# One transpose into 16 rows of 128 in place of four into 4 rows of 512, for the negated maxima of an attention kernel

## The chip, the cores and the metric

One NeuronCore of one Trainium2 chip runs the whole program. The metric is the device time in microseconds of one execution, the median of three. Engines are named as in the profile: PE (TensorE matmul; PEld is its weight load), DVE (VectorE), ACT (ScalarE), POOL (GpSimd), SP (SyncE, which issues nearly all DMAs; SPq is its queue).

## What is computed

The kernel is a pre-norm cross-attention block with a residual. Two batches of 512 query tokens and 1024 context tokens, hidden size 1024, 32 heads of 32; keys and values are both the raw context.

```
x   = (hidden - mean) * rsqrt(var + eps) * ln_gamma + ln_beta
Q   = split_heads(x @ Wq.T);  K = V = split_heads(ctx)
scores = Q @ K.T * 32**-0.5;  scores = where(mask, scores, -inf)
out = hidden + merge_heads(softmax(scores) @ V) @ Wout.T
```

All inputs and outputs are float32.

## The kernel before

**Steps.** The attention part runs in 16 steps: 8 groups of 4 heads (128 hidden columns) times 2 batches. A step works on 4 heads, 512 queries and 1024 keys. It is cut into 8 slots (`tt`), one for each tile of 128 keys. In a slot PE makes the scores of the four heads (`scores`, L903, into the two PSUM banks `SX`), ACT exponentiates them (`exps`, L587, into `PR`), PE multiplies the previous slot's probabilities with the values (`values`, L919, into `PV`), and the row sums are gathered partly by POOL adds (L470), partly by PE (`sum_probs`, L909). The scores of a slot come in two pairs: heads 0 and 1, then heads 2 and 3. The score of head h goes to bank h % 2, so its matmul waits (L902) until the exponential two scores earlier has been taken from that bank.

**Split operands.** To multiply at full precision with fast matmuls, keys and queries are held as a high and a low part, stacked on partitions: rows 0 to 95 of `KS` and `QS` hold the parts of one head, row 96 (`MASK`) the mask, and rows 97 and 98 (`BIAS`) the high and the low part of minus the row maximum on the query side, with ones on the key side. So the score matmul itself subtracts the maximum.

**Maxima.** The maximum of each query row is found one step ahead. For step n + 1 there are 16 items (4 heads times `ST` = 4 tiles of 128 queries): PE computes 128 queries by 1024 keys into one of two PSUM buffers `MX` (`max_item`, L883, two matmuls), and DVE reduces it to one negated column of `mx` (`maximum`, L703). Then the bias item turns these 16 columns into rows: PE transposes (`bias_item`, L889), ACT copies the result as the high part `BTh` (`bias_high`, L548), DVE subtracts to get the low part `BTl` (`bias_low`, L709), and SP sends each with one DMA into rows 97 and 98 of `QS` (`bias_rows`, L333 and L334). The first score matmul of the next step waits for both DMAs (`bias_in`, L901). Column order before is query tile times 4 plus head, so that four transposes, each of a window of 128 columns that starts 4 columns further, put tile st of all four heads on rows 0 to 3 at columns st * 128. The windows make `mx` 140 columns wide per step parity; PE computes all 128 output rows each time.

**Order.** The order of the work is written out by hand in the tables `FIRST_STEP` (step 0) and `STEP`. In a slot PE does scores 0 and 1, the values of the slot before, the first list of items, scores 2 and 3, the first item of the second list, sums, the rest of the second list. In `STEP` slot 5 ends with the last two maxima items of step n + 1; slot 6 has the first maxima item of step n + 2 and then the bias item behind scores 2 and 3; slot 7 has maxima items 1, 2 and 3 of step n + 2. All these items take the two `MX` buffers in turn; an item waits (L991, `mx_freed`) until DVE has emptied the buffer two items earlier. ACT takes `bias_high` behind the exponentials of scores 2 and 3 of its slot. DVE takes its items in the order of the table, and runs the three parts of `invert_sums` at slots 2, 5 and 7 (the last one, L725, falls right behind `bias_low`). Steps 1 to 12 run in a loop of four unrolled steps, three times; steps 13, 14 and 15 are written out. Step 14 has the bias item alone in slot 6, and two transposes of output weights (L895) in slot 7. The bias item of step 0 stands in the projection phase ahead of the steps, between L846 projections.

Of the kernel before, what the change touches and what calls it, by code (L numbers as in the profile page):

```python
# [22 lines left out]
F32 = mybir.dt.float32  # L23
F32R = mybir.dt.float32r
BF16 = mybir.dt.bfloat16
U8 = mybir.dt.uint8
ALU = mybir.AluOpType
ACT = mybir.ActivationFunctionType

BATCH, S, HID = 2, 512, 1024  # L30
T = 1024
HD = 32
P = 128
HPG = P // HD
# [6 lines left out]
ST = S // P  # L41
# [15 lines left out]
M_ITEMS = HPG * ST  # L57
# [50 lines left out]
def is_first(n):  # L108

    return isinstance(n, int) and n == 0  # L110
# [51 lines left out]
def build(nc, x, ctx, mask, wq, wout, gamma, beta, out):  # L162
    def sb(name, shape, dt):
        return nc.alloc_sbuf_tensor(name, shape, dt)


    ident = sb("ident", [P, P], F32)
# [35 lines left out]
    rsum = sb("rsum", [P, S], F32)  # L203
    rcol = sb("rcol", [P, S // DVE_T], F32)
    warm = sb("warm", [P, 1], F32)
    BTh = sb("BTh", [HPG, S], F32R)
    BTl = sb("BTl", [HPG, S], F32R)


    mx = sb("mx", [P, 2, (ST - 1) * HPG + P], F32)  # L210
    onesrow = QA[0:2, STEPS - 8:STEPS - 4, :]
    maskadd = QA[0:BATCH, STEPS - 4:STEPS - 2, :].rearrange("p n s -> p (n s)")
    maskrow = rsum[0:BATCH, 0:T // 4].bitcast(U8)
# [15 lines left out]
    MX = [nc.alloc_psum_tensor(f"MX{i}", [P, T], F32) for i in range(2)]  # L229
# [19 lines left out]
    m_ready, mx_freed, bt_ready, bt_hi, bt_lo = (  # L249
        sem("m_ready"), sem("mx_freed"), sem("bt_ready"), sem("bt_hi"), sem("bt_lo"))  # L250
# [26 lines left out]
    with nc.Block() as block:  # L277
# [212 lines left out]
        def _(act):  # L490
# [53 lines left out]
            def bias_high(n, par):  # L544
                act.wait_ge(bt_ready, n + 1)
                if not is_first(n):
                    act.wait_ge(bias_in, 32 * n)
                nc.scalar.activation(BTh[:, :], MX[par][0:HPG, 0:S], ACT.Copy).then_inc(bt_hi, 1)  # L548

            act.sem_inc(q_copied, 2)  # L550
            act.wait_ge(keys_in, STACKED)
# [12 lines left out]
            for g in range(2, GROUPS):  # L564
                if g + 1 < GROUPS:
                    act.wait_ge(q_done, BATCH * g)
                    wt_high(g + 1)
                else:
                    bias_high(0, BUFFER["bias", 0])
                    act.wait_ge(q_done, BATCH * g)  # L570
                    nc.scalar.activation(warm[:, :], cols[:, 0:1], ACT.Exp)
                    key_high(1, BUFFER["keys", 1])
                for b in range(BATCH):
                    q_copy(BATCH * g + b, BATCH * g + b)
# [20 lines left out]
            def high_and_bias(n, items, at):  # L595
                for kind, a, i in items:
                    if kind == "keys":
                        key_high(n + a, at % 2)
                    if kind == "bias":
                        bias_high(n + a, at % 2)  # L600
                    at += 1
                return at
# [19 lines left out]
        def _(dve):  # L622
# [74 lines left out]

            def maximum(n, u, i, par):

                h, st = divmod(i, ST)  # L700
                c = st * HPG + h
                dve.wait_ge(m_ready, M_ITEMS * n + i + 1)
                nc.vector.tensor_reduce(mx[:, u % 2, c:c + 1], MX[par][:, :], mybir.AxisListType.X, ALU.max,  # L703
                                        negate=True).then_inc(mx_freed, 1)

            def bias_low(n, par):

                dve.wait_ge(bt_hi, n + 1)
                nc.vector.tensor_tensor(BTl[:, :], MX[par][0:HPG, 0:S], BTh[:, :].bitcast(F32), ALU.subtract).then_inc(bt_lo, 1)  # L709
                dve.wait_ge(bt_lo, n + 1)  # L710
                dve.sem_inc(mx_freed, 1)

# [18 lines left out]
            for g in range(1, GROUPS):  # L731
                for item in WITH_GROUP[g]:
                    if item[0] == "wq":
                        w_low(item[1])
                    if item[0] == "max":
                        maximum(0, 0, item[1], BUFFER[item])
                if g == GROUPS - 4:
                    split_queries(1)
            bias_low(0, BUFFER["bias", 0])
            key_low(1, BUFFER["keys", 1])  # L740

# [9 lines left out]
            def step(n, u, items, at, sums_at=SUMS_AT, first=False):  # L751
                for tt in range(TT):
                    if tt in sums_at and not first:
                        invert_sums(n - 1, sums_at.index(tt))
                    for kind, a, i in items[tt][0] + items[tt][1]:
                        if kind == "keys":
                            if a == 2:
                                split_queries(n + a)
                            key_low(n + a, at % 2)
                        if kind == "bias":  # L760
                            bias_low(n + a, at % 2)
                        if kind == "wout":
                            wout_parts(i, at % 2)
                        if kind == "max":
                            maximum(n + a, u + a, i, at % 2)
                        at += 1
# [44 lines left out]
        def _(pe):  # L811
# [73 lines left out]
                ins.then_inc(m_ready, 1)  # L885

            def bias_item(n, u, par):
                for st in range(ST):
                    ins = nc.tensor.transpose(MX[par][:, st * P:(st + 1) * P], mx[:, u % 2, st * HPG:st * HPG + P], ident[:, :])  # L889
                ins.then_inc(bt_ready, 1)  # L890

            def wout_item(o, par):
                pe.wait_ge(wo_in[o % 2], 16 * (o // 2 + 1))
# [46 lines left out]
            def before_step_0(at):  # L940

                kind, i = ORDER[at]
                old, o = ORDER[at - 2]
                if old == "wq":
                    pe.wait_ge(wt_lo, o + 1)
                elif old == "keys":
                    pe.wait_ge(mx_freed, 1)
                elif old == "max":
                    pe.wait_ge(mx_freed, 1 + o + 1)
                if kind == "wq":  # L950
                    wt_transposes(i)
                elif kind == "max":
                    max_item(0, 0, i, at % 2)
                elif kind == "keys":
                    keys_item(i, i, at % 2, 1)
                else:
                    pe.wait_ge(mx_freed, 1 + M_ITEMS)
                    bias_item(0, 0, at % 2)
# [25 lines left out]
            def step(n, u, items, at, loads, freed, first=False):  # L984

                last_kind = None
                for tt in range(TT):
                    def mx_item(kind, a, i):
                        nonlocal at, freed, last_kind

                        pe.wait_ge(mx_freed, freed - (kind != "bias" or last_kind != ("max", M_ITEMS - 1)))  # L991
                        if kind == "keys":
                            keys_item(n + a, u + a, at % 2, loads)
                        elif kind == "bias":
                            bias_item(n + a, u + a, at % 2)
                        elif kind == "wout":
                            wout_item(i, at % 2)
                        else:
                            if first and i == 0:
                                pe.wait_ge(rows_in[a], LATER_ROWS)  # L1000
                            max_item(n + a, u + a, i, at % 2)
                        at += 1
                        freed = freed + 1
                        last_kind = (kind, i)
# [83 lines left out]
```

## Time and profile before

| | |
|---|---|
| runs | 741.23 us median of 3 (739.92 to 744.85) |
| profiled execution | 742.85 us, of which the span from first to last instruction is 741.0 |
| PE busy | 692.4 us (93%), 3585 matmuls |
| DVE busy | 484.0 us (65%) |
| ACT busy | 350.1 us (47%) |
| POOL busy | 391.7 us (53%) |
| mean granted clock of PE | 0.984 |
| SP queue (q1) | 67.64 MB, 33.2% of 16 DMA engines |

Busy time of PE counts modelled ends of pipelined matmuls, so 93% says that PE is seldom without work, not that every matmul on it sets the time. What sets the end is read from the chain of waits, and what a single instruction is worth from the timeline around it. Times of the trace are counted from the start of the span; "idle" in brackets is the time that the engine stood still before the instruction, with what ended it.

### The profile page before, as it was taken

To read this page: it belongs to the slowest core of one execution; us is meant where nothing else is said; L and a number is where in the kernel's file an instruction comes from. 1 tells how busy PE (TensorE), PEld (TensorE's weight loads), DVE (VectorE), ACT (ScalarE), POOL (GpSimd) and SP (SyncE) were. 2 spreads that over 40 slices of the span, in tenths; PEclk is the share of its full clock that TensorE was granted. 3 is DMA by queue.
4 is the path that set the end of the run, shared out by engine and by line. 5 is a ranking of instruction groups with operands and counts; after the bars stand their busy time and mean duration, and the time that the engine had idled before them with its cause. 6 is when DMAs were issued, how large, how long until landed. Compare 5 with 4: busy or idle time off the path is not lost.

```text
span 741.0 us, 10854 instructions
## 1 busy us (share of the span) xinstructions
PE 692.4 (93%) x3585; PEld 397.8 (54%) x3585; DVE 484.0 (65%) x496; ACT 350.1 (47%) x613; POOL 391.7 (53%) x106
## 2 busy tenths in 40 slices
PE   2789999878999999999999999999999999699998
PEld 2578788533444454444444444444444444378886
DVE  6762442057687878878788788887888677723231
ACT  3741112334565666656666566665665666300000
POOL 1000000047396797877978779688796798800000
PEclk9999999879999999999999999999999999999999
DMA  9620100515516235253351532515425104031331
GB/s 345 169 71 29 58 0 1 128 39 128 124 42 151 64 96 129 59 128 72 85 142 43 128 82 77 152 33 127 101 58 128 57 1 144 29 113 64 107 113 57
DMA packets 39518, 68.10 MB, mean 92 GB/s; under 512 B 5284, under 2 KB 21798, under 8 KB 39470
## 3 DMA queue, kind: packets, MB, share of 16 engines
q1 hardware_dynamic: 39444, 67.64, 33.2%
q8 instruction: 17, 0.28, 0.1%
q14 instruction: 21, 0.17, 0.1%
q10 hardware_dynamic: 36, 0.01, 0.0%
HBM read 25.18 MB, written 4.19 MB: 40 GB/s over the span
## 4 chain that ended last, share of the span: by engine, by line
PE 84%; DVE 6%; SPq 3%; DMA 2%; ACT 2%; issue 1%; POOL 1%; ACTq 0%; POOLq 0%; DVEq 0%
PE SX L903 18%; PE MX L883 17%; PE PV L919 16%; PE MX L1047 12%; PE SM L909 6%; PE PV L846 5%; PE SM L846 4%; DVE mx L703 2%; PE MX L823 2%; POOL acc L470 1%; PE MX L895 1%; PE SX L838 1%; DMA PR<-in_x 1%; PE MX L889 1%; ACT PR L504 1%
## 5 line engine op out<-in xcount | busy, mean ns | idle before, releaser
L703 DVE TENSOR_REDUCE mx<-MX 128x1 f32<-128x1024 f32 x256 | 303.1, 1220 | 139.6 <-PE MX L883 139.3
L587 ACT ACTIVATE PR<-SX 128x512 f32<-128x512 f32 x512 | 277.4, 594 | 187.4 <-PE SX L903 187.3
L470 POOL TENSOR_TENSOR acc<-acc,PR 128x2048 f32<-128x2048 f32 x64 | 293.5, 4586 | 31.9 <-ACT PR L587 25.4
L470 POOL TENSOR_TENSOR acc<-PR 128x2048 f32<-128x2048 f32 x16 | 73.3, 4580 | 222.0 <-ACT PR L587 143.5
L903 PE MATMUL SX<-R 99*128 99x512 f32 x512 | 180.1, 431 | 2.3 <-ACT PR L587 1.5
L883 PE MATMUL MX<-R 97*128 97x512 f32 x512 | 164.0, 417 | 17.0 <-DVE mx L703 7.2
L903 PEld LDWEIGHTS SX<-R 99*128 99x128 f32 x512 | 88.4, 189 | 112.2 <-ACT PR L587 91.8
L883 PEld LDWEIGHTS MX<-R 97*128 97x128 f32 x512 | 89.2, 189 | 105.1 <-DVE mx L703 63.3
L919 PE MATMUL PV<-PR,C 128*32 128x512 f32 x1024 | 138.7, 614 | 0.1
L1047 PE MATMUL MX<-R 128*128 128x512 f32 x192 | 46.8, 404 | 5.6 <-DVE R L782 5.6
L791 DVE TENSOR_TENSOR PR<-PR,MX 128x512 f32<-128x512 f32 x16 | 11.0, 688 | 58.5 <-PE MX L1047 56.9
L1047 PEld LDWEIGHTS MX<-R 128*128 128x128 f32 x192 | 37.5, 197 | 15.2 <-issue 7.3
L919 PEld LDWEIGHTS PV<-PR,C 128*32 128x32 f32 x1024 | 20.2, 108 | 39.2 <-issue 38.9
L1047 PE MATMUL MX<-R,KTh 128*128 128x512 f32 x128 | 40.1, 389 | 0.0
L909 PE MATMUL SM<-PR,ones 128*32 128x512 f32 x256 | 34.1, 604 | 0.0
L458 POOL TENSOR_TENSOR QA<-QA,rsum 128x512 f32 (+1 forms) x16 | 22.7, 1419 | 12.9 <-DVE rsum L725 12.9
L1047 PEld LDWEIGHTS MX<-R,KTh 128*128 128x128 f32 x128 | 24.0, 188 | 5.0
L542 ACT ACTIVATE QA<-SM 128x512 f32<-128x512 f32 x8 | 4.8, 598 | 44.8 <-PE SM L846 44.8
L846 PE MATMUL PV<-R 128*128 128x512 f32 x96 | 25.5, 411 | 0.2 <-DVE R L660 0.2
L1047 PE MATMUL MX<-R,KTl 128*128 128x512 f32 x64 | 24.9, 389 | 0.0
L664 DVE TENSOR_TENSOR KTl<-MX,KTh 128x1024 fp32r<-128x1024 f32 x16 | 19.4, 1215 | 7.0 <-ACT KTh L520 7.0
L696 DVE TENSOR_TENSOR QT<-QA,QT 128x512 fp32r<-128x512 f32 x16 | 22.6, 1412 | 0.5
(75 smaller groups left out, 517.7 us busy)
## 6 DMA issues: line engine op xcount, KB each, us to landing
R<-KTh SPq DMA_DIRECT2D x64, 256.0 KB, 4.3
PR<-in_x SPq DMA_DIRECT2D x16, 512.0 KB, 4.2
C<-in_ctx SPq DMA_DIRECT2D x16, 512.0 KB, 3.5
R<-KTl SPq DMA_DIRECT2D x64, 128.0 KB, 3.8
R<-QT SPq DMA_DIRECT2D x64, 128.0 KB, 2.5
acc<-in_L_xattn_Wq SPq DMA_DIRECT2D x8, 512.0 KB, 3.6
R<-QT SPq DMA_DIRECT2D x64, 64.0 KB, 2.1
C<-in_L_xattn_Wout SPq DMA_DIRECT2D x8, 512.0 KB, 3.2
```

The costliest lines, as they stand in the source:

```text
L458: nc.gpsimd.tensor_tensor(at, at, rsum[:, :], ALU.mult).then_inc(attn_done, 1)
L470: nc.gpsimd.tensor_tensor(acc[:, :, :], a, PR[:, tt % RING, :, :], ALU.add).then_inc(pool_used, 1)
L587: nc.scalar.activation(PR[:, tt % RING, h, :], SX[h % 2][:, :], ACT.Exp, scale=SCALE).then_inc(exp_done, 1)
L664: nc.vector.tensor_tensor(KTl[:, :], MX[par][:, :], KTh[:, :].bitcast(F32), ALU.subtract).then_inc(kt_lo, 1)
L696: nc.vector.tensor_tensor(QTl, q, QTh.bitcast(F32), ALU.subtract).then_inc(qt_lo, 1)
L703: nc.vector.tensor_reduce(mx[:, u % 2, c:c + 1], MX[par][:, :], mybir.AxisListType.X, ALU.max, negate=True).then_inc(mx_freed, 1)
L846: ins = nc.tensor.matmul(QP[b][:, :], w[W_IN[g]][:, k * P:(k + 1) * P], v[b][:, k, :], start=(k == 0 and o == 0), stop=(k == KCH - 1 and o ...
L883: ins = nc.tensor.matmul(MX[par][:, cs], QS[u % RING][0:BIAS, h, st * P:(st + 1) * P], KS[u % RING][0:BIAS, h, cs], start=True, stop=True)
L903: nc.tensor.matmul(SX[h % 2][:, :], KS[u % RING][0:ROWS, h, tt * P:(tt + 1) * P], QS[u % RING][0:ROWS, h, :], start=True, stop=True).then_ ...
L909: ins = nc.tensor.matmul(SM[h * HD:(h + 1) * HD, :], ones[:, :], tile(h), start=start, stop=stop, skip_group_check=True)
L919: ins = nc.tensor.matmul(PV[h * HD:(h + 1) * HD, :], C[u % RING][:, tt, h * HD:(h + 1) * HD], PR[:, tt % RING, h, :], start=(tt == 0), sto ...
L1047: ins = nc.tensor.matmul(MX[q][:, cs], a[q][:, g, :], w[half][:, g, :], start=(g == 0 and o == 0), stop=(g == GROUPS - 1 and o == 2))
```

## The change

The 16 columns of maxima keep item order (head times 4 plus query tile), and one transpose turns all of them into rows 0 to 15, with the 128 queries of an item on 128 columns. `BTh` and `BTl` become 16 rows of 128 in place of 4 rows of 512; their bytes in order of rows are the same, so the two DMAs at L333 and L334 keep their code and their destination, with 16 source rows of 512 bytes in place of 4 of 2048. The ACT copy and the DVE subtraction work on 16 partitions by 128 columns. `mx` shrinks to 128 columns per parity. `M_ITEMS` is 16.

```diff
-    BTh = sb("BTh", [HPG, S], F32R)
-    BTl = sb("BTl", [HPG, S], F32R)
+    BTh = sb("BTh", [M_ITEMS, P], F32R)
+    BTl = sb("BTl", [M_ITEMS, P], F32R)
-    mx = sb("mx", [P, 2, (ST - 1) * HPG + P], F32)
+    mx = sb("mx", [P, 2, P], F32)
@@ bias_high
-                nc.scalar.activation(BTh[:, :], MX[par][0:HPG, 0:S], ACT.Copy).then_inc(bt_hi, 1)
+                nc.scalar.activation(BTh[:, :], MX[par][0:M_ITEMS, 0:P], ACT.Copy).then_inc(bt_hi, 1)
@@ maximum
-                h, st = divmod(i, ST)
-                c = st * HPG + h
-                nc.vector.tensor_reduce(mx[:, u % 2, c:c + 1], MX[par][:, :], mybir.AxisListType.X, ALU.max,
+                nc.vector.tensor_reduce(mx[:, u % 2, i:i + 1], MX[par][:, :], mybir.AxisListType.X, ALU.max,
                                         negate=True).then_inc(mx_freed, 1)
@@ bias_low
-                nc.vector.tensor_tensor(BTl[:, :], MX[par][0:HPG, 0:S], BTh[:, :].bitcast(F32), ALU.subtract).then_inc(bt_lo, 1)
+                nc.vector.tensor_tensor(BTl[:, :], MX[par][0:M_ITEMS, 0:P], BTh[:, :].bitcast(F32), ALU.subtract).then_inc(bt_lo, 1)
@@ bias_item
-                for st in range(ST):
-                    ins = nc.tensor.transpose(MX[par][:, st * P:(st + 1) * P], mx[:, u % 2, st * HPG:st * HPG + P], ident[:, :])
-                ins.then_inc(bt_ready, 1)
+                nc.tensor.transpose(MX[par][:, 0:P], mx[:, u % 2, :], ident[:, :]).then_inc(bt_ready, 1)
```

## Rows read from the trace of the kernel before

**Rows 1.** The page: shares of the chain that ended last, by line.
```profile
PE SX L903 18%; PE MX L883 17%; PE PV L919 16%; PE MX L1047 12%; PE SM L909 6%; PE PV L846 5%; PE SM L846 4%; DVE mx L703 2%; PE MX L823 2%; POOL acc L470 1%; PE MX L895 1%; PE SX L838 1%; DMA PR<-in_x 1%; PE MX L889 1%; ACT PR L504 1%
```
**Rows 2.** The chain that ended last, slots 6 and 7 of step 7: start us, us, what.
```profile
396.85 0.44 PE MX L889 x4
...
397.81 1.00 PE PV L919 x8
398.81 0.68 PE MX L883 x2
...
399.50 1.24 DVE mx L703
...
400.78 0.73 PE MX L883 x2
```
**Rows 3.** Timeline, slot 6 of step 7: start us, us, engine line op, idle before.
```profile
396.18 1.09 ACT L587 ACTIVATE PR<-SX 128x512 f32<-128x512 f32 x2 [0.61 <-PE SX L903]
...
397.31 0.19 PEld L903 LDWEIGHTS SX<-R 99*128 99x128 f32 x1
...
397.74 0.16 PEld L919 LDWEIGHTS PV<-PR,C 128*32 128x32 f32 x8 [0.24 <-issue]
```
**Rows 4.** Timeline, PEld, slot 6 of step 7 and of step 14: no transposes, transposes alone.
```profile
394.21 0.19 PEld L903 LDWEIGHTS SX<-R 99*128 99x128 f32 x1 [0.21 <-ACT PR L587]
...
609.38 0.19 PEld L903 LDWEIGHTS SX<-R 99*128 99x128 f32 x1 [0.30 <-ACT PR L587]
```
**Rows 5.** Timeline, ACT, DVE and SP behind the transposes of step 7.
```profile
397.41 0.59 ACT L548 ACTIVATE BTh<-MX 4x512 fp32r<-4x512 f32 x1
...
398.03 0.68 DVE L709 TENSOR_TENSOR BTl<-MX,BTh 4x512 fp32r<-4x512 f32 x1
...
398.86 0.71 DVE L725 STREAM_TRANSPOSE rsum<-rcol 128x512 f32<-128x512 f32 x1 [0.15 <-DVE BTl L709]
...
399.43 0.59 SPq L334 DMA_DIRECT2D R<-BTl  x1
```
**Rows 6.** Groups by line and shape: xcount | busy us, mean ns | idle before.
```profile
L520 ACT ACTIVATE KTh<-MX 128x1024 fp32r<-128x1024 f32 x16 | 16.4, 1023 | 0.9 <-PE MX L823 0.8
...
L678 DVE COPY cols<-SM 128x128 f32<-128x128 f32 x1 | 0.3, 272 | 0.0
```
**Rows 7.** Timeline, PEld: last maxima item, then the next two groups, three places.
```profile
401.40 0.30 PEld L903 LDWEIGHTS SX<-R 99*128 99x128 f32 x2 [0.32 <-issue]
...
402.06 0.16 PEld L919 LDWEIGHTS PV<-PR,C 128*32 128x32 f32 x8 [0.36 <-issue]
...
409.82 0.30 PEld L883 LDWEIGHTS MX<-R 97*128 97x128 f32 x2 [0.84 <-DVE mx L703]
...
410.95 0.16 PEld L919 LDWEIGHTS PV<-PR,C 128*32 128x32 f32 x8 [0.37 <-issue]
...
553.20 0.30 PEld L883 LDWEIGHTS MX<-R 97*128 97x128 f32 x2 [0.82 <-DVE mx L703]
...
553.74 0.30 PEld L903 LDWEIGHTS SX<-R 99*128 99x128 f32 x2 [0.24 <-DMA R<-BTl]
...
554.39 0.16 PEld L919 LDWEIGHTS PV<-PR,C 128*32 128x32 f32 x8 [0.35 <-issue]
```
**Rows 8.** The chain that ended last, turn of the loop, steps 4 to 5.
```profile
309.07 1.78 issue
```
**Rows 9.** The chain that ended last, projection phase and the end of step 0.
```profile
127.53 0.44 PE MX L889 x4
...
182.61 0.58 ACT BTh L548
```
**Rows 10.** Timeline, PE, first scores of step 1.
```profile
186.65 0.73 PE L903 MATMUL SX<-R 99*128 99x512 f32 x2 [0.60 <-DMA R<-BTl]
```
**Rows 11.** Windows, step 1: us, busy of PE, PEld, DVE, ACT, POOL, PEclk, DMA, GB/s.
```profile
187.00:218.60 31.60, 31.22 (x165) 14.66 (x163) 22.15 (x23) 19.45 (x35) 20.27 (x5) 0.95 0.37 93
```
**Rows 12.** L312, query rows of 64 KB each: from issue to landing.
```profile
DMA to landing us min/median/max: 2.1/2.1/3.0
```

## The prediction

> **What bounds the kernel now.** I read the page first, then the chain that ended last in order of time, and then the timeline around each bias item. The page says that PE carries most of the chain, and that the transposes at L889 are on it with 1% [rows 1]. In the middle steps the chain shows them as one piece of 0.44 us for four, 0.11 us each [rows 2]. Taken at its word this makes three transposes fewer worth 0.33 us a step. But the chain follows what released each instruction last in the record; it doesn't say how much later the next thing that it waits for came. That is what the timeline has to answer.
>
> In slot 6 PE's order is scores 2 and 3, one maxima item, the four transposes, scores 0 and 1 of slot 7, values. Score 1 needs the bank that the exponential of score 3 of slot 6 empties. ACT's pair of exponentials runs from 396.18 for 1.09 us, to 397.27; the weight load of score 1 starts at 397.31 and that of the values at 397.74, 0.43 later [rows 3]. So score 1 starts 0.04 us behind the exponential, which hangs on scores 2 and 3 ahead of the transposes. PE is busy in the whole stretch, but with work that fits under ACT's two exponentials. Two other places show the same. In the slot before, two maxima items (no transposes) lie in that gap, and the load of score 1 at 394.21 is put down to ACT, with 0.21 us idle. In step 14 the transposes stand alone there, and it is again ACT that releases score 1 at 609.38, with 0.30 us idle: there PE waits even with four transposes [rows 4].
>
> **Three transposes less, middle steps.** They go from a place where score 1 waits for ACT in any case. Moved earlier is score 0 only. Value: 0, in 13 steps (1 to 13) and in step 14; the cover is the pair of exponentials of 1.09 us. If the cover were gone, each would cost its 0.33 us. So the bounds are 0 and 0.33 us for each of 14 places, 4.6 us; I take 0, since [rows 3] has the load only 0.04 us behind the exponential's end, and [rows 4] shows idle time there.
>
> **The copy and the subtraction.** ACT's copy takes 0.59 us for 512 columns [rows 5] and 1.023 for 1024 [rows 6], so 0.00085 us a column and about 0.26 us for 128: 0.33 less. DVE's subtraction takes 0.68 us for 512 [rows 5]; the nearest row for 128 columns out of PSUM is a copy of 0.272 us [rows 6]: 0.40 less. The number of partitions, 4 or 16, I price at nothing: ACT moves 128x512 in the same time as 4x512 (1.09 us for a pair, [rows 3], against 0.59 for one, [rows 5]). What do they bring in a middle step? ACT: the exponentials of slot 7 start some 0.3 us earlier, but PE does values and a maxima item before it needs them. DVE: BTl starts at 398.03, when the maxima reduction before it ends, not when the copy ends, so an earlier copy gives nothing; its own 0.40 us lets L725 (398.86) and then the reduction at 399.50 start earlier. But that reduction waits for its maxima item too, which PE makes from 398.81 for 0.68, to 399.49 [rows 2], and PE's item hangs on the values, which did not move. So the reduction stays at 399.50, and so does the last maxima item at 400.78, which waits for it. Value 0; bound from above: 0.08, from the end of L725 at 399.57 [rows 5] to 399.49.
>
> **The start of the next step.** Here the change does reach the path. The low part's DMA is issued at 399.43 [rows 5], and the first scores' load starts at 401.40, 1.97 later [rows 7]. From the load of the last maxima item (400.78) to that of the values (402.06) it takes 1.28 us; where no bias is waited for, the same three groups take 1.13 (409.82 to 410.95) [rows 2, 7]. At the end of step 12 the profile itself names the bias DMA: 0.24 us idle of the load, 1.19 from 553.20 to 554.39 [rows 7], or 0.06 more than 1.13. With the change BTl ends 0.40 us earlier and its DMA is issued 0.40 us earlier; the load could start 0.34 behind the maxima item's, some 0.28 earlier than now. The wait goes if the landing is no more than 0.12 us slower. Nine of the starts in the middle look like that of step 8, two like that of step 13 (12 to 13, 13 to 14). At the two turns of the loop ACT, not PE, is late: it stands 1.78 us in issue [rows 8], and nothing is gained. The last start, 14 to 15, has PE full with L895 and gains nothing. Price: 2 times 0.06 = 0.12 sure; 9 times 0.15 = 1.35 if the wait is all DMA, 0 if it is the sequencer's own work in the loop (the profile says "issue", not DMA, at these nine). I take half, 0.65.
>
> **Ahead of step 0.** There the transposes stand between PE projections, one behind the other: 0.44 us [rows 9] becomes 0.11, 0.33 us gained, on PE's own path. Nothing covers them.
>
> **End of step 0.** Here the chain runs through the whole bias path: BTh at 182.61 [rows 9], BTl, the two DMAs, the first scores of step 1 at 186.65 with 0.60 us of idle put down to the DMA [rows 10]. The copy gives 0.31 (0.58 to about 0.27), BTl 0.40: 0.71 us. The maxima items beside it wait for DVE and move by as much or nearly: 0.4 to 0.6. Taken 0.7, bounds 0.3 and 0.7.
>
> **The DMAs.** Each has 16 source rows of 512 bytes in place of 4 of 2 KB. No row has this form. From above: the query rows, 64 KB in one DMA, land in 2.1 us [rows 12] against the 1.97 here, 0.13 more with 8 times the bytes. From below: no change, as less is to move in a row. I take no change. The Trainium skill says, in "DMA: Bandwidth & Descriptors", section Why a DMA increments its semaphore by 16 and not by 1, that a DMA is spread over the largest number of engines up to 16 that divides its outer dimension, and is complete when all of these are: 4 engines would become 16 here. No row shows the count; the rival below is where that would tell.
>
> **Sum.** 0.33 + 0.7 + 0.12 + 0.65 = 1.8 us. The profiled execution would go from 742.85 to 741.0, its span from 741.0 to 739.2. The median of the runs, 741.23, lies 1.6 below the profiled one; I predict 741.2 - 1.8 = 739.4 us. That is 0.24% less. A measurement of this kernel can tell about 1% (7.4 us) from no change.
>
> **Rivals.** *PE's time counts in full* (chance 0.07). What speaks for it: the transposes stand on the chain, and PE is called 93% busy. Against it: [rows 3, 4]. Then 14 times 0.33 = 4.6 more go, and with the starts in full 0.7 more: 741.2 - 7.1 = 734.1 us. By the Trainium skill, "TensorE: Matmul & The Clock Gate", section Back-to-back issue gap, a matmul of 128 columns in a stream of weight loads and matmuls takes some 81 ns, so an estimate from it would make the 14 places worth 14 times 0.24 = 3.4 us, and the time 735.3; the trace has 110 ns here.
>
> *The bias DMA lands later* (0.07), the other side. In the place of a wait for BTl comes a longer one for 16 pieces. It decides at each start of a step, from a landing that is 0.4 us slower than now, where the earlier issue is used up; each further 0.1 us costs 13 starts 1.3 us (the turns of the loop have ACT's stand as cover, [rows 8]). Of the nearest row the slowest case is 3.0 us, 1.0 more than here [rows 12]: 0.6 times 13 = 7.8 us, less the 0.33, so 748.7 us. Against it: its median is 2.1, and it moves 8 times the bytes.
>
> *The clock* (0.06). In step 1, behind the stand at the end of step 0, the granted clock is 0.95 on the mean of 31.6 us [rows 11]; with the levels of 2.4 and 1.2 GHz that is some 3.2 us at the lower one, which cost half of it, 1.6 us. A shorter stand could spare it: 739.4 - 1.6 = 737.8 us. Or less PE work in the steps could let it fall elsewhere, for as much: 741.0. For the whole change to be void of effect (the starts bound by issue, all else hidden) leaves 0.33 + 0.7: 740.2, and is within the forecast.
>
> **How the numbers follow.** The forecast (hidden transposes, 739 to 740.5) has 0.80. Its own width from the bounds: gains from 0.33 + 0.3 + 0.12 = 0.75 to 0.33 + 0.7 + 0.12 + 1.35 + 14 times 0.08 = 3.6, so 737.6 to 740.5; the three runs before spread from 739.9 to 744.9, which a median of three shares in part, 2.5 us upward and some below. Range: 735.0 to 743.5, where the rivals of the full price and of the late DMA are mostly left out. Faster by over 1% (under 733.8) needs more than every gain in full: 0.04. Slower by over 1% (over 748.6) needs the late DMA at its worst row: 0.04. Within 1%: 0.92.
>
> **What would show it.** In the trace after: L889 with 16 transposes in place of 64, and in slot 6 the load of score 1 idle and released by ACT, about 0.04 us behind the pair of exponentials, with the values 0.43 behind it. If instead the stretch from scores 2 of slot 6 to the values shrinks by 0.3, the full price was right. BTh near 0.26 us, BTl near 0.28. From the last maxima item to the values at the start of a step 1.13 in place of 1.28; if it stays, it was issue; if it grows, and the DMA is named, the landing was late. The length of a middle step should shrink by no more than 0.2. Wrong would be the forecast if steps shrink by more than 0.3, or lengthen.

## The result, and the profile after

The kernel after takes 740.61 us, the median of 22 runs (737.73 to 743.68), against 743.27 for 22 runs of the kernel before (739.92 to 745.47). The ratio is 0.9965, with a 95% interval of 0.9951 to 0.9980: between 1.5 and 3.6 us less, 2.7 in the medians. More runs moved the median of the kernel before from the 741.23 of the first three to 743.27; a gain is read from the ratio, since medians taken at different times are not comparable to a microsecond. The profiled execution has a span of 740.4 us, 0.6 less than before, although it gained more than that in its middle steps; what took it back is shown below.

From the page of the kernel after: busy time by engine, and the chain's shares by line. The counterparts are in the table before and in [rows 1].

```profile
PE 691.1 (93%) x3537; PEld 394.4 (53%) x3537; DVE 478.8 (65%) x496; ACT 345.1 (47%) x613; POOL 391.5 (53%) x106
...
PE SX L899 18%; PE MX L881 17%; PE PV L915 16%; PE MX L1043 12%; PE SM L905 6%; PE PV L844 5%; PE SM L844 4%; DVE mx L701 2%; PE MX L821 2%; SPq L303 1%; SPq L311 1%; PE MX L891 1%; PE SX L836 1%; DMA PR<-in_x 1%; SPq L312 1%
```

PE has 48 matmuls fewer (16 times three), and the transposes are off the list of the chain. That is the picture of a gain on PE, and it misleads. The chain of slots 6 and 7 of step 7 in the kernel after, which answers to [rows 2]:

```profile
397.62 0.11 PE MX L886
397.73 0.86 PE SX L899 x2
398.58 0.99 PE PV L915 x8
399.58 0.68 PE MX L881 x2
...
400.28 1.24 DVE mx L701
...
401.56 0.73 PE MX L881 x2
```

The transposes shrank from 0.44 to 0.11 us, and the two scores behind them grew from 0.52 (397.29 to 397.81) to 0.86. The values start 0.96 us behind the transposes' start, as before (396.85 to 397.81 in [rows 2]). The timeline says why; its rows answer to [rows 3]:

```profile
396.94 1.09 ACT L587 ACTIVATE PR<-SX 128x512 f32<-128x512 f32 x2 [0.64 <-PE SX L899]
...
397.59 0.19 PEld L899 LDWEIGHTS SX<-R 99*128 99x128 f32 x1 [0.24 <-ACT PR L587]
...
398.08 0.19 PEld L899 LDWEIGHTS SX<-R 99*128 99x128 f32 x1 [0.30 <-ACT PR L587]
...
398.51 0.16 PEld L915 LDWEIGHTS PV<-PR,C 128*32 128x32 f32 x8 [0.25 <-issue]
```

ACT's pair of exponentials ends at 398.03; the load of score 1 follows at 398.08 and that of the values 0.43 behind it. The weight path now stands 0.24 and then 0.30 us for ACT: the time taken from the transposes became idle time in front of the same event.

The copy, the subtraction, the transposition behind it and the low part's DMA, in the timeline of the kernel after (see [rows 5]), then the three weight loads at the start of the next step (see [rows 7]):

```profile
397.92 0.25 ACT L548 ACTIVATE BTh<-MX 16x128 fp32r<-16x128 f32 x1
...
398.79 0.27 DVE L707 TENSOR_TENSOR BTl<-MX,BTh 16x128 fp32r<-16x128 f32 x1
...
399.09 0.52 SPq L333 DMA_DIRECT2D R<-BTh  x1
...
399.21 0.71 DVE L723 STREAM_TRANSPOSE rsum<-rcol 128x512 f32<-128x512 f32 x1 [0.15 <-DVE BTl L707]
...
399.65 0.59 SPq L334 DMA_DIRECT2D R<-BTl  x1
...
401.56 0.30 PEld L881 LDWEIGHTS MX<-R 97*128 97x128 f32 x2 [0.82 <-DVE mx L701]
...
401.90 0.42 PEld L899 LDWEIGHTS SX<-R 99*128 99x128 f32 x2
...
402.69 0.16 PEld L915 LDWEIGHTS PV<-PR,C 128*32 128x32 f32 x8 [0.37 <-issue]
```

From the last maxima item to the values it takes 1.13 us (401.56 to 402.69) in place of 1.28, and the first scores' load has no idle time. The DMA issued at 399.65 has landed by about 401.5. The two DMAs themselves, all 16 of each, from the views of the two tiles in the kernel after (duration of the high part's issue in ns, least, median and most; then from issue to landing of the low part, which the view doesn't give for the kernel before):

```profile
L333 SPq DMA_DIRECT2D R<-BTh x16: 509/520/532, 129.5 to 609.8; - x16
...
DMA to landing us min/median/max: 1.8/1.8/1.9
```

The issue of the high part in the timeline of the kernel before, ahead of the low part's in [rows 5]:

```profile
398.73 0.65 SPq L333 DMA_DIRECT2D R<-BTh  x1
```

So the low part is issued 0.56 us behind the high part (399.09 to 399.65) where it was 0.70 (398.73 to 399.43). The landing itself did not get quicker: where PE does wait for it, at the end of step 0, it is let go 2.01 us behind the issue before (184.63 to 186.64) and 1.97 after (184.70 to 186.67), and the last update of the semaphore in the traces comes 1.86 us behind the issue before and 1.85 after, in the median of 16.

The pages have the packets of all DMAs, the kernel before first, then after:

```profile
DMA packets 39518, 68.10 MB, mean 92 GB/s; under 512 B 5284, under 2 KB 21798, under 8 KB 39470
```

```profile
DMA packets 40286, 68.10 MB, mean 92 GB/s; under 512 B 5668, under 2 KB 22694, under 8 KB 40238
```

Of packets under 512 B there are 384 more, 12 for each of the 32 bias DMAs; of those under 2 KB 896 more, 28 for each. One such DMA is 8 packets before, 4 of them under 512 B and 4 of 2 KB, and 32 after, 16 under 512 B and 16 of 512 B.

One whole middle step by the view of windows, from the keys' transposes of one step to those of the next: in the kernel before (first fence) and after (us, busy of PE, PEld, DVE, ACT, POOL, granted clock, DMA share, GB/s).

```profile
373.05:403.39 30.34, 29.96 (x165) 14.16 (x164) 25.07 (x24) 19.26 (x36) 24.35 (x7) 1.00 0.38 96
```

```profile
373.81:404.03 30.22, 29.84 (x163) 13.90 (x161) 24.75 (x24) 18.91 (x36) 24.33 (x7) 1.00 0.39 96
```

A step gains 0.12 us. Over the eleven steps from step 2's keys to step 13's it is 335.14 us before and 334.00 after: 1.14. Eight of the eleven starts are of the kind that the profile calls "issue", and give 0.97 together, 0.12 each; the start of step 13 gives 0.04; the two at the turns of the loop give 0.01 and 0.12.

In the projection phase the piece of [rows 9] shrank from 0.44 to this, with the keys' transposes right behind it (chain, kernel after):

```profile
128.42 0.11 PE MX L886
```

At the end of step 0 the bias path is shorter (timeline, kernel after; compare [rows 9, 10]):

```profile
183.55 0.25 ACT L548 ACTIVATE BTh<-MX 16x128 fp32r<-16x128 f32 x1
...
184.70 0.59 SPq L334 DMA_DIRECT2D R<-BTl  x1
...
186.68 1.22 PE L899 MATMUL SX<-R 99*128 99x512 f32 x2 [0.27 <-DMA R<-BTl]
```

From the copy to the first scores it takes 3.13 us in place of 4.04 (182.61 to 186.65), 0.91 less. But in this execution the granted clock of PE was down at its lower level, 1.2 GHz, for longer in step 1 than in the one before, as the mean over 20 us shows (window 178 to 198 us, the kernel before first, then after):

```profile
178.00:198.00 20.00, 16.70 (x85) 7.49 (x87) 12.10 (x13) 8.89 (x16) 5.59 (x2) 0.91 0.29 71
```

```profile
178.00:198.00 20.00, 17.13 (x77) 7.34 (x75) 11.87 (x13) 8.95 (x17) 5.80 (x2) 0.83 0.26 66
```

A mean of 0.91 is 3.6 us of the 20 at half clock, 0.83 is 6.8 us. That is 1.6 us of work lost. The two spans then add up as follows (after less before): 0.56 us more up to the keys' transposes of the projection phase (127.70 and 128.26), 0.68 more from there to step 2's, 1.14 less over the eleven steps, 0.05 less to step 14's last slot, and 0.65 less behind it, where nothing was changed: 0.6 less. The second term is where the lower clock lies. The first lies where the change touches nothing but the transposes ahead of step 0, which got shorter; what made it longer is not known.

### The profile page after: what moved, and what is told of

Same layout as the page of the kernel before. It is cut to its first block, busy times and chain, and to the rows that moved or that the text cites. A ratio compares the mean times of both kernels' runs of the same rounds, so it can differ in the third digit from the quotient of the medians.

```text
span 740.4 us, 10758 instructions
## 1 busy us (share of the span) xinstructions
PE 691.1 (93%) x3537; PEld 394.4 (53%) x3537; DVE 478.8 (65%) x496; ACT 345.1 (47%) x613; POOL 391.5 (53%) x106
## 4 chain that ended last, share of the span: by engine, by line
PE 84%; DVE 6%; SPq 4%; DMA 2%; ACT 2%; issue 2%; ACTq 0%
PE SX L899 18%; PE MX L881 17%; PE PV L915 16%; PE MX L1043 12%; PE SM L905 6%; PE PV L844 5%; PE SM L844 4%; DVE mx L701 2%; PE MX L821 2%; SPq L303 1%; SPq L311 1%; PE MX L891 1%; PE SX L836 1%; DMA PR<-in_x 1%; SPq L312 1%
## 5 line engine op out<-in xcount | busy, mean ns | idle before, releaser
L899 PE MATMUL SX<-R 99*128 99x512 f32 x512 | 182.4, 432 | 2.1 <-ACT PR L587 1.7
L821 PE MATMUL MX<-ident,C 128*128 128x128 f32 x128 | 18.4, 291 | 5.1 <-DMA C<-in_ctx 5.1
```

The costliest lines, as they stand in the source:

```text
L821: ins = nc.tensor.transpose(MX[par][:, t * P:(t + 1) * P], C[u % RING][:, t, :], ident[:, :])
L899: nc.tensor.matmul(SX[h % 2][:, :], KS[u % RING][0:ROWS, h, tt * P:(tt + 1) * P], QS[u % RING][0:ROWS, h, :], start=True, stop=True).then_ ...
```

## Experiments

All times in one table. "Eleven steps" is the time from the start of step 2's keys' transposes to step 13's; "to step 2" that from the keys' transposes of the projection phase (127.70 before) to step 2's; "clock" the mean granted clock from 178 to 198 us. These three are of the one profiled execution each. Each ratio is to runs of the kernel before that were made beside that kernel, and their medians differ: 744.35 us (28 runs) for the first with three, the one with seven everywhere, the wide subtraction and the kernel before with the early high part; 743.61 (35) for the kernel after again, the second with three, the wide copy and the kernel after with the early high part; 742.94 (28) for the last four rows. So medians compare only within such a group.

| kernel | median us (runs) | ratio to before, interval | eleven steps | to step 2 | clock |
|---|---|---|---|---|---|
| before | 743.27 (22) | | 335.14 | 92.89 | 0.91 |
| after | 740.61 (22) | 0.9965, 0.9951 to 0.9980 | 334.00 | 93.57 | 0.83 |
| after, again | 740.53 (12) | 0.9974, 0.9959 to 0.9988 | 334.05 | 92.64 | 0.83 |
| three idle transposes | 739.37 (6) | 0.9942, 0.9922 to 0.9961 | 334.03 | 90.98 | 0.91 |
| three, again | 738.95 (12) | 0.9953, 0.9936 to 0.9970 | 334.17 | 90.16 | 1.00 |
| seven idle transposes | 744.57 (12) | 1.0007, 0.9995 to 1.0019 | 338.74 | 90.75 | 1.00 |
| wide subtraction | 741.85 (12) | 0.9973, 0.9958 to 0.9988 | 334.11 | 92.88 | 0.83 |
| before, early high part | 741.74 (11) | 0.9961, 0.9946 to 0.9976 | 334.01 | 93.31 | 0.83 |
| wide copy | 741.87 (12) | 0.9979, 0.9960 to 0.9999 | 334.00 | 93.56 | 0.83 |
| after, early high part | 739.95 (12) | 0.9960, 0.9941 to 0.9980 | 334.15 | 91.36 | 0.91 |
| seven in step 0 only | 739.03 (9) | 0.9951, 0.9934 to 0.9967 | 334.23 | 91.75 | 0.91 |
| the same, early high part | 738.66 (8) | 0.9940, 0.9921 to 0.9960 | 334.27 | 89.83 | 1.00 |
| three in step 0 only | 740.57 (12) | 0.9969, 0.9952 to 0.9985 | 334.15 | 93.51 | 0.83 |
| three, but not in step 0 | 740.14 (12) | 0.9958, 0.9941 to 0.9974 | 334.03 | 91.07 | 0.91 |

### PE's time given back: three transposes more

```diff
 bias_item (kernel after)
+                for d in range(3):
+                    c = (1 + d % 7) * P
+                    nc.tensor.transpose(MX[par][:, c:c + P], mx[:, u % 2, :], ident[:, :])
                 nc.tensor.transpose(MX[par][:, 0:P], mx[:, u % 2, :], ident[:, :]).then_inc(bt_ready, 1)
```

> The kernel after, with three more transposes of the same maxima into unused columns of the same buffer ahead of the real one: PE works as much as before the change, all else stays changed. Nothing of the result is changed. Theory (the transposes lie under ACT's pair of exponentials): a middle step stays at 30.2 us as after, not 30.34 as before; only the one in the projection phase comes back, 0.33 us, so the time is 0.9970 of the kernel before. Rival (PE's time counts in full): each of 14 steps grows by 0.33 us to 30.5, 4.6 us in all, and the time is above the kernel before.

Eleven steps took 334.03 us, as after. Slot 6 of step 7, PEld timeline, and one step's window in this kernel:

```profile
394.58 0.48 PEld L902 LDWEIGHTS SX<-R 99*128 99x128 f32 x2
...
395.30 0.16 PEld L918 LDWEIGHTS PV<-PR,C 128*32 128x32 f32 x8 [0.24 <-issue]
...
370.60:400.83 30.23, 29.85 (x166) 14.26 (x165) 24.74 (x24) 18.98 (x36) 24.36 (x7) 1.00 0.39 96
```

The slot's score 2 was loaded at 393.19, so it is 2.11 us to the values, the same as after (396.40 to 398.51). So the transposes are worth nothing in the middle steps, to 0.01 us a step: the rival that PE's time counts in full is out. The ratio missed what was expected, 0.9970: it is 0.9942 (0.9922 to 0.9961), so this kernel came out faster than the one after; see the clock below.

### Past the cover: seven transposes more

The same edit with `range(7)`.

> The kernel after with seven more transposes, so eight in the place: 0.77 us more of PE than after, which is past the cover. Theory: four transposes just fit (the load of score 1 stood 0.04 us behind the exponentials before), so the four beyond it count, 0.44 us less the little room: a middle step of 30.6 us, 14 times 0.35 to 0.44 or 5 to 6 us over the kernel after, some 1.004 of the kernel before. Rival (PE's time always counts): 0.77 us a step, 31.0, and 10.8 us. If it stays at 30.2, the cover is wider than the row says.

```profile
397.94 0.30 PEld L902 LDWEIGHTS SX<-R 99*128 99x128 f32 x2
...
398.62 0.16 PEld L918 LDWEIGHTS PV<-PR,C 128*32 128x32 f32 x8 [0.37 <-issue]
...
373.52:404.14 30.62, 30.24 (x170) 14.60 (x168) 24.53 (x24) 18.99 (x36) 24.38 (x7) 1.00 0.38 95
```

These are the loads of scores 0 and 1 (now two in one, with no wait for ACT between) and of the values in the timeline, and the window of a step. A step is 30.62 us, 0.40 over the kernel after, for 0.77 us more of PE; over eleven steps it is 4.74 us, 0.43 each. By the run before this one the first three fit, and the other four are 0.44 us of PE: the transposes of the kernel before just filled the room. Three to take away there bring nothing, four to add cost nearly their full price. The ratio was expected at some 1.004 and is 1.0007 (0.9995 to 1.0019), so the runs show about half of the 5 to 6 us that the steps lose. The stretch to step 2 took 90.75 us at a clock of 1.00 in this trace, less than the 92.64 and 93.57 of the kernel after; that the medians gain as much there is not shown.

### The subtraction wide again

```diff
-    BTl = sb("BTl", [M_ITEMS, P], F32R)
+    BTl = sb("BTl", [M_ITEMS, ST, P], F32R)
 bias_low
-  nc.vector.tensor_tensor(BTl[:, :], MX[par][0:M_ITEMS, 0:P], BTh[:, :].bitcast(F32), ALU.subtract)
+  nc.vector.tensor_tensor(BTl[:, :, :], MX[par][0:M_ITEMS, 0:S].rearrange("p (a c) -> p a c", a=ST),
+                          BTh[:, :].bitcast(F32).unsqueeze(1).to_broadcast([M_ITEMS, ST, P]), ALU.subtract)
```

> The kernel after, with DVE's subtraction over 512 columns as before (16 x 4 x 128, of which the DMA takes the first 128); the copy, the transpose and the form of the DMAs stay changed. Nothing of the result is changed. Theory A (the shorter subtraction alone removes the wait at the start of a step): the wait is back, the stretch from the last maxima item to the values 1.28 us, a middle step 30.34. Theory B (the quicker issue and landing of the 16-piece DMAs give part): BTl's DMA is issued 0.40 later and lands at 0.43 later than needed at most, so the stretch stays near 1.13 to 1.18 and a step at 30.2 to 30.25.

```profile
396.84 0.67 DVE L707 TENSOR_TENSOR BTl<-MX,BTh 16x512 fp32r<-16x512 f32 x1
...
397.54 0.52 SPq L333 DMA_DIRECT2D R<-BTh  x1
...
398.10 0.59 SPq L334 DMA_DIRECT2D R<-BTl  x1
...
400.06 0.31 PEld L900 LDWEIGHTS SX<-R 99*128 99x128 f32 x2 [0.16 <-issue]
...
400.74 0.16 PEld L916 LDWEIGHTS PV<-PR,C 128*32 128x32 f32 x8 [0.36 <-issue]
```

Theory B, but for one half of its reason only. With the subtraction at its old 0.67 us, the first scores' load is 0.12 us late again, but the values follow the last maxima item (399.60) in 1.14 us: the matmuls ahead still cover it. So the shorter subtraction is not needed for the gain; the DMA pair gives enough by itself. What it gives is the issue: the second DMA starts 0.56 us behind the first (397.54 to 398.10) in place of 0.70. The landing gives nothing: the load starts 1.96 us behind the second issue (398.10 to 400.06), as it did in the kernel before (1.97, 399.43 to 401.40). A load that is late by 0.28 us cost 0.15 before, and one late by 0.12 costs 0.01 here. That the shorter subtraction would do by itself was not run; its 0.40 us against the 0.28 says so, as an estimate.

### The kernel before with the high part sent early

```diff
 bias_rows (kernel before)
-                sp.wait_ge(bt_lo, n + 1)
+                sp.wait_ge(bt_hi, n + 1)
                 sp.dma_start(QS[r][BIAS:BIAS + 1, :, :].bitcast(F32), BTh[:, :].bitcast(F32)).then_inc(bias_in, 16)
+                sp.wait_ge(bt_lo, n + 1)
                 sp.dma_start(QS[r][BIAS + 1:ROWS, :, :].bitcast(F32), BTl[:, :].bitcast(F32)).then_inc(bias_in, 16)
```

> The kernel before, with SP sending the high part as soon as it is copied, and not only when the low part is ready too: the low part's DMA is then issued some 0.65 us earlier. Four transposes, the wide copy and subtraction stay. Theory (what the change gains in the steps is the wait for the bias DMA at their start): a middle step goes from 30.34 to 30.2 with this alone, the end of step 0 gains 0.5 to 0.65 us, and the time is 0.997 of the kernel before. Rival (the nine starts are bound by the sequencer's issue): 30.34 stays, and the time is within 0.1% of the kernel before.

Four transposes, 4 rows of 512, and yet 334.01 us for eleven steps. Timeline and window of a step:

```profile
397.71 0.65 SPq L333 DMA_DIRECT2D R<-BTh  x1
...
398.43 0.59 SPq L335 DMA_DIRECT2D R<-BTl  x1
...
400.82 0.42 PEld L904 LDWEIGHTS SX<-R 99*128 99x128 f32 x2
...
401.60 0.16 PEld L920 LDWEIGHTS PV<-PR,C 128*32 128x32 f32 x8 [0.36 <-issue]
...
372.73:402.94 30.21, 29.83 (x166) 14.26 (x165) 25.08 (x24) 19.26 (x36) 24.36 (x7) 1.00 0.39 96
```

The low part goes out 0.70 us behind the subtraction's start in place of 1.40 (398.03 to 399.43 in [rows 5]); the wait at the start is gone and the step is the same as in the kernel after. This one wait moved in SP's order reproduces the whole gain of the middle steps: that gain is the wait for the bias DMA, at the starts too where the profile says "issue". The rival that these are bound by the sequencer is out. The 0.5 to 0.65 us expected at the end of step 0 can't be read from this trace, whose stretch to step 2 is 93.31 us at a clock of 0.83.

### The copy wide again

```diff
-    BTh = sb("BTh", [M_ITEMS, P], F32R)
+    BTh = sb("BTh", [M_ITEMS, S], F32R)
 bias_high
-  nc.scalar.activation(BTh[:, :], MX[par][0:M_ITEMS, 0:P], ACT.Copy)
+  nc.scalar.activation(BTh[:, :], MX[par][0:M_ITEMS, 0:S], ACT.Copy)
 bias_low, bias_rows: BTh[:, 0:P] for BTh[:, :]
```

> The kernel after, with ACT's copy over 512 columns as before (the subtraction and the DMA take its first 128). Nothing of the result is changed. Theory (the copy is off the path in the middle: the subtraction waits for the reduction before it, and the next exponentials are not waited for): a middle step stays at 30.2 us; only the end of step 0 loses 0.3 us. Rival (ACT's exponentials behind the copy pace PE): a step grows by up to 0.33 us to 30.5, 4.6 us in all.

```profile
397.26 0.57 ACT L548 ACTIVATE BTh<-MX 16x512 fp32r<-16x512 f32 x1
...
397.74 1.05 ACT L587 ACTIVATE PR<-SX 128x512 f32<-128x512 f32 x2
...
373.16:403.38 30.22, 29.84 (x163) 13.91 (x162) 24.73 (x24) 19.14 (x36) 24.35 (x7) 1.00 0.38 96
```

The exponentials behind the copy start 0.48 us after it in place of 0.21 (397.92 to 398.13 in the kernel after), and the step doesn't move: 334.00 us for eleven. At the end of step 0 it is 3.45 us from the copy to the first scores (182.59 to 186.04) in place of 3.13: the 0.3 us that were expected there. In the runs it is 0.9979, 1.3 us over the kernel after beside it (741.87 against 740.53); the intervals overlap, and the 1.0 us beyond the expected 0.3 is not explained.

### The early high part in the kernel after

The same edit of `bias_rows` as above.

> The kernel after with the early high part of the DMA pair as well, as in the run of the kernel before with it. Theory: the wait at the starts of the middle steps is gone already, so a middle step stays at 30.2 us and only the end of step 0 can gain, at most 0.5 us: the same time as the kernel after within what can be told, 0.996 of the kernel before. Rival (the starts still wait): steps under 30.2.

334.15 us for eleven steps, so nothing is left to gain there; 739.95 us, 0.9960, which can't be told from the kernel after.

### The clock in step 1

The kernel with three idle transposes was faster than the one after it. I ran both again side by side.

> The kernel after once more, beside the kernel with three idle transposes, since executions of one kernel differ by how long the clock stays at its lower level in step 1 (none to 6.5 us in the traces so far). Middle steps of 30.22 us again, ratio between 0.995 and 0.998; a low clock in step 1 of another length than the 6.5 us of the first trace if it is chance.

> The kernel with three idle transposes once more, beside the kernel after. Theory: 0.3 us slower than the kernel after, which can't be told, so the same ratio within the intervals, and steps of 30.21. Rival (the extra transposes keep PE's clock up and make this kernel faster than the one after): its ratio again below that of the kernel after by 0.002, and a shorter time at the lower clock in step 1.

Again 1.6 us faster (738.95 against 740.53, 12 runs each; 0.9953 against 0.9974, intervals that overlap in part). The kernel after had the mean of 0.83 a second time, where chance was expected to give another; the kernel with three had 0.91 and then 1.00. The eleven steps are equal to 0.12 us. The stretch before them is not, and it goes with the clock: here are the windows of the kernel with three (second run), with seven, and of the kernel after again.

```profile
178.00:198.00 20.00, 17.55 (x98) 8.01 (x94) 13.58 (x15) 10.56 (x21) 8.21 (x2) 1.00 0.39 94
```

```profile
178.00:198.00 20.00, 17.76 (x98) 8.19 (x98) 14.22 (x15) 9.95 (x20) 8.13 (x3) 1.00 0.37 93
```

```profile
178.00:198.00 20.00, 17.49 (x83) 7.50 (x75) 11.76 (x13) 8.96 (x17) 5.61 (x2) 0.83 0.30 71
```

New theory: idle transposes in the stand at the end of step 0 keep PE at 2.4 GHz into step 1. Four kernels were made for it: seven transposes only there, in the buffer's other bank behind the real one; the same with the early high part; the three only there; and the three everywhere but there.

```diff
 bias_item (kernel after; the third and fourth kernel have the loop ahead of the real transpose,
 with range(3) and c as above, the fourth under the opposite condition)
                 nc.tensor.transpose(MX[par][:, 0:P], mx[:, u % 2, :], ident[:, :]).then_inc(bt_ready, 1)
+                if isinstance(n, int) and n == 1:
+                    for d in range(7):
+                        c = (4 + d % 4) * P
+                        nc.tensor.transpose(MX[par][:, c:c + P], mx[:, u % 2, :], ident[:, :])
```

> The kernel after with seven transposes more only in the bias item at the end of step 0, behind the real one (so nothing waits for them) and into the buffer's other bank, where PE stands 0.74 us for a reduction. Nothing of the result is changed. Theory (PE's work in that stand keeps the clock at its upper level into step 1): granted clock of the stretch 178 to 198 us at 0.91 to 1.00 in place of 0.83, the time up to step 1's keys some 1.5 to 3 us less than in the kernel after, middle steps 30.22; about 739 us, 0.9945 of the kernel before. Rival (the length at the lower clock is chance): 0.83 or a mixture, and the time of the kernel after, 0.997.

> The same with the early high part of the DMA pair as well: the version that should be the fastest of this study. Theory: as the run before, and up to 0.5 us less at the end of step 0; 738.5 us, 0.994 of the kernel before. Rival (chance): 0.996 as the kernel after with the early high part alone.

> The kernel with three idle transposes, but only those at the end of step 0. Theory (these three are what made that kernel faster than the one after): 739.3 us, 0.9950 of the kernel before, clock 0.91 to 1.00 from 178 to 198 us. Rival (chance, or the others): 0.997, as the kernel after, and 0.83.

> The kernel with three idle transposes everywhere but at the end of step 0: the projection phase and steps 1 to 14. Theory: the time of the kernel after and 0.33 us more, 0.9975 of the kernel before, clock 0.83 from 178 to 198 us, middle steps 30.21. Rival: 0.995, as with all of them.

Windows of the second and of the third of these:

```profile
178.00:198.00 20.00, 18.37 (x107) 8.60 (x106) 13.97 (x15) 10.94 (x21) 8.64 (x2) 1.00 0.42 101
```

```profile
178.00:198.00 20.00, 17.59 (x80) 7.70 (x78) 11.22 (x13) 8.32 (x16) 5.12 (x2) 0.83 0.28 69
```

The theory is not shown, and holds in part at most. Seven in the stand gave 0.9951 and 0.9940, with clocks of 0.91 and 1.00. The three in step 0 alone, where 0.9950 and a higher clock were expected, gave 0.9969 and 0.83, as the kernel after; the three everywhere else, where 0.9975 and 0.83 were expected, gave 0.9958 and 0.91, which the intervals don't tell from either the seven or the three in step 0. What the table does show is that the stretch to step 2 goes with the length at the lower clock: 89.8 to 90.8 us where the clock was 1.00, 91.0 to 92.9 at 0.91, 92.6 to 93.6 at 0.83, up to 3.7 us apart, more than the whole change is worth. What decides among the three in one execution stays open, and so does how far the medians follow it: the record of the runs has only the mean clock of a whole execution, and at one and the same mean of 0.983 the kernel before took from 741.7 to 745.8 us in the runs of one group.

The kernel with seven in step 0 and the early high part has the lowest median, 738.66 us, 0.9940 (0.9921 to 0.9960). It is faster than the kernel before; against the kernel after (0.9965 and 0.9974) the intervals still touch.

## Why the prediction was right, and where a step was off

**The transposes in the middle steps: nothing.** As forecast. The load of score 1 stands 0.05 us behind the exponentials as it stood 0.04 before, and giving the three transposes back changes a step by 0.01 us. That the room was just full is shown by the seven: 0.40 us a step for 0.77 us of work.

**Copy and subtraction.** 0.25 and 0.27 us, forecast 0.26 and 0.28. Off the path in the middle, by the wide copy (30.22) and the wide subtraction (values 1.14 behind the maxima item).

**The start of a step.** Forecast 0.12 sure and half of 1.35 for the nine that were named "issue", 0.77 in all, with 1.47 as the bound. Measured 1.14 over eleven steps and 0.05 more from step 13's keys to step 14's last slot. The stretch is 1.13 us, the number forecast. The term taken at half was too low: the DMA was the gate at the nine as well, which the early high part in the kernel before shows. Its full price was a little too high, since such a start gave 0.12 us and not 0.15, and the two sure ones gave 0.04 and 0.05 in place of 0.06 each. The turns of the loop, forecast at nothing, gave 0.01 and 0.12; over the kernels with this gain a turn scatters from 31.0 to 31.3 us, so this is not told from nothing.

**The DMAs.** Forecast: no change, with up to 0.13 later as the bound. For the landing that was right: 1.97 us from issue to PE's release before, 1.96 with the new form, in the same place. What the forecast left out is the issue: SP takes 0.52 us for the first in place of 0.65, so the second, which the next step waits for, starts 0.13 us earlier. The wide subtraction shows that this alone is enough in the middle steps, where the forecast gave the whole gain to the subtraction. The late-landing rival fell. The Trainium skill, in "DMA: Bandwidth & Descriptors", section Why a DMA increments its semaphore by 16 and not by 1, has the DMA spread over the largest number of engines up to 16 that divides the outer dimension of both sides, and each of these write to the semaphore behind its data. The traces agree with 4 engines before and 16 after, if each of the packets under 512 B is such a write: 4 in one bias DMA before, 16 after. The wider spread neither hastened nor delayed the landing by more than 0.04 us.

**Ahead of step 0.** 0.44 to 0.11 us, as forecast; whether it reaches the end isn't shown, since the first 127 us differ by up to 2.1 us between the traces.

**End of step 0.** Forecast 0.7; the bias path itself got 0.91 shorter, some 0.72 of it by copy and subtraction, 0.14 by the earlier second issue. How much of it reached the end isn't settled, since the clock moves this stretch by more. At a mean clock of 0.91 the stretch to step 2 was 92.89 us before and 90.98 to 91.75 in four kernels with the narrow copy and subtraction (three of them with idle transposes, the other with the early high part): 1.1 to 1.9 less.

**The sum.** Forecast 1.8 us, measured 2.7 (1.5 to 3.6). The terms as the traces have them, 0.33 + 1.2 + 0.9, make 2.4, if all of the first and the last reach the end. That the forecast time of 739.4 us lies only 1.2 us from the measured 740.61 is in part luck: it started from a median of three that lay 2.0 us under the later one, and that error had the other sign than the gain that was 0.9 too small. The clock, which the forecast had as a rival with 0.06, did not bring its 1.6 us: in the trace after it was low for longer, not shorter. A chance of 0.06 was too little for something that goes with up to 3.7 us in the same stretch between traces; it decides what one profiled execution shows.

## What to carry to other kernels

A matmul on the chain of waits is worth its time only until the next event that its successors wait for: look how far behind that event they start, since a distance near zero means that less work ahead brings nothing and more work costs all of it. When a small result travels by copy, subtraction and DMA to the next stage, look at when it leaves: here one wait moved in SP's order, high part first, gave as much in the steps as reshaping the whole path. And for effects of a few tenths of a per cent compare a repeated stage from trace to trace (here eleven steps, equal to 0.3 us among all kernels without the wait and without the seven transposes in each step) before the runs' medians.

## What the runs showed of the hardware

- Two DMAs of 8 KB each, SBUF to SBUF into one partition, from 16 source rows of 512 bytes rather than 4 of 2 KB: the issue of the first took 0.52 us in place of 0.65, that of the second 0.59 in both; the landing behind the second issue was the same, 1.85 us against 1.86 by the semaphore's last update, and PE started 1.96 and 1.97 us behind the issue.
- In a step's start PE's load stood 0.32 us idle, which the profile calls "issue"; sending the DMA earlier removed it, so it was a wait for that DMA.
- ACT's copy out of PSUM took 0.25 us for 16x128, 0.57 for 16x512 and 0.59 for 4x512; DVE's subtraction 0.27, 0.67 and 0.68: of these sizes the columns set the time, not the 4 or 16 partitions.
- The granted clock from 178 to 198 us had one of three means, 1.00, 0.91 or 0.83, in fourteen traces, with 89.8 to 93.6 us for the stretch that holds it. Most of the spread of the traces lies there and in the first 127 us (2.1 us).
